# Column words of the edge tiles packed into the row of step words in a graph network's build loop

### What is the reference?

```python
h = relu(layernorm(x))
agg_src  = segment_sum(h[src], dst)
agg_edge = segment_sum(edge_attr, dst)
x = x + relu(concat([h, agg_src, agg_edge]) @ W.T + b)
h = relu(layernorm(x))
# two rounds of the mean over a node's edges
h   = relu((segment_sum(h[src], dst) / max(deg, 1)) @ W1_l + b1 + h @ W1_r)
out = relu((segment_sum(h[src], dst) / max(deg, 1)) @ W2_l + b2 + h @ W2_r)
x = x + out
```

### What was edited?

Of the eight column words of a half, six are used, three for each group of tiles. The set-up now makes one word of the three of a group, low + 128 * (middle + 128 * high), by a matmul with a weighted selection matrix (`col_pack`) in place of plain selection. ScalarE copies these 196 words into the free twelfth word of each quarter of the row of step words, instead of copying two stretches of column words to a row of their own. In the loop TensorE no longer loads column words; it takes the packed word out of the registers that the steps' load filled, and unpacks it with six register operations ahead of each edge group.

```diff
-        tile_words = shared[32:33, 21888:21888 + (NTILE + 2 * TILES_IT) // PAIR].bitcast(I32).rearrange("p (a k) -> p a k", k=TILES_IT)
...
+        col_pack = edge_t[:, 5256:5256 + P // GROUP_TILES]
...
-            for c in range(2):
-                pe.wait_ge(S["diff_taken"], c + 1)
-                for j in range(min(8, TBLK - 8 * c)):
-                    mm = pe.matmul(banks[32:33, c, j * 64:(j + 1) * 64], col_c[:, 8 * c + j:8 * c + j + 1], ident[:, ::PAIR], start=True, stop=True)
-                mm.then_inc(S["rows_up"], 1)
+            for b in range(TBLK):
+                mm = pe.matmul(flat[1][0:1, 256 + b * 16:272 + b * 16], col_c[:, b:b + 1], col_pack, start=True, stop=True)
+            mm.then_inc(S["rows_up"], 1)
...
-                tile_regs = [registers(pe, TILES_IT // PAIR, f"tile{u}_") for u in range(2)]
+                col_regs = [[registers(pe, 4, f"col{u}_{k}_") for k in range(2)] for u in range(2)]
...
-                        def edges(k):
+                        def edges(k, packed):
                             bank = 2 * u + k
-                            col = [0] + [pe.snap(g, donate=True, min_val=0, max_val=EDGE_COLS - SPREAD) for g in tile_regs[u][4 * k + 1:4 * k + 4]]
+                            low, middle, high, rest = col_regs[u][k]
+                            pe.reg_alu(rest, packed, COL_UNIT, ALU.python_divide)
+                            pe.reg_alu(low, rest, -COL_UNIT, ALU.mult)
+                            pe.reg_alu(low, low, packed, ALU.add)
+                            pe.reg_alu(high, rest, COL_UNIT, ALU.python_divide)
+                            pe.reg_alu(middle, high, -COL_UNIT, ALU.mult)
+                            pe.reg_alu(middle, middle, rest, ALU.add)
+                            col = [0] + [pe.snap(g, donate=True, min_val=0, max_val=EDGE_COLS - SPREAD) for g in (low, middle, high)]
...
                         steps(0, at, first_regs[u][HALF:HALF + 2])
-                        pe.load(tile_regs[u], tiles[:, u * 8:u * 8 + 8])
-                        edges(0)
+                        edges(0, first_regs[u][QUART - 1])
                         pe.load(last_regs[u], row[:, 2 * QUART * u + QUART:2 * QUART * (u + 1)])
                         at = slots(last_regs[u][0:HALF])
                         steps(1, at, last_regs[u][HALF:HALF + 2])
-                        edges(1)
+                        edges(1, last_regs[u][QUART - 1])
...
-            for c in range(2):
-                act.wait_ge(S["rows_up"], c + 2)
-                n = min(512, NTILE // PAIR - c * 512)
-                act.activation(tile_words.rearrange("p a k -> p (a k)")[:, c * 512:c * 512 + n], banks[32:33, c, 0:n], ACT.Copy).then_inc(S["words_taken"], 1)
+            quarts = words.rearrange("p a (q k) -> p a q k", k=QUART)
+            act.wait_ge(S["rows_up"], 2)
+            act.activation(quarts[:, :, :, QUART - 1], flat[1][0:1, 256:256 + NGROUP].rearrange("p (a q) -> p a q", q=4), ACT.Copy).then_inc(S["words_taken"], 1)
...
+            link(dve.tensor_scalar(col_pack, ident[:, 3 * PAIR::GROUP_TILES], float(COL_UNIT), None, ALU.mult))
+            link(dve.tensor_tensor(col_pack, col_pack, ident[:, 2 * PAIR::GROUP_TILES], ALU.add))
+            link(dve.tensor_scalar(col_pack, col_pack, float(COL_UNIT), None, ALU.mult))
+            dve.tensor_tensor(col_pack, col_pack, ident[:, PAIR::GROUP_TILES], ALU.add)
```

More of the change, by code:

```diff
@@ L25 @@
 EDGE_COLS = 128
+COL_UNIT = 128
 PER = 7
@@ L582, in message_passing @@
         PER_SLOT = [13, 12, 12, 2]
-        WORDS = 7
+        WORDS = 6
         OUT_STORES = 4 + 4 * LOOPS + 1
@@ L967, in build @@
                     row = words[:, bass.ds(it, 1), :].rearrange("p a k -> p (a k)")
-                    tiles = tile_words[:, bass.ds(it, 1), :].rearrange("p a k -> p (a k)")
                     for u in range(2):
@@ L1135, in _ @@
             act.activation(bases[:, 4:4 + NGROUP], flat[1][64:65, 32:32 + NGROUP], ACT.Copy).then_inc(S["words_taken"], 1)
-            for c in range(2):
-                act.wait_ge(S["rows_up"], c + 2)
-                n = min(512, NTILE // PAIR - c * 512)
-                act.activation(tile_words.rearrange("p a k -> p (a k)")[:, c * 512:c * 512 + n], banks[32:33, c, 0:n], ACT.Copy).then_inc(S["words_taken"], 1)
+            quarts = words.rearrange("p a (q k) -> p a q k", k=QUART)
+            act.wait_ge(S["rows_up"], 2)
+            act.activation(quarts[:, :, :, QUART - 1], flat[1][0:1, 256:256 + NGROUP].rearrange("p (a q) -> p a q", q=4), ACT.Copy).then_inc(S["words_taken"], 1)
             act.wait_ge(S["stats_ready"], 1)
             act.activation(std[:, :], mean_var[:, :, 1], ACT.Sqrt, bias=eps).then_inc(S["std_ready"], 1)
-            act.wait_ge(S["rows_up"], 4)
+            act.wait_ge(S["rows_up"], 3)
             act.activation(ends_row, flat[1][96:97, 0:NDUO], ACT.Copy).then_inc(S["words_taken"], 1)
             steps = banks[0:1, :, :].rearrange("p a c -> p (a c)")[:, 0:NSTEP].rearrange("p (a s) -> p a s", s=STEPS_ROW)
-            quarts = words.rearrange("p a (q k) -> p a q k", k=QUART)
             nines = steps.rearrange("p a (q k) -> p a q k", k=HALF)
@@ L1148, in _ @@
             act.activation(quarts[:, :, :, 0:HALF], nines, ACT.Copy).then_inc(S["words_taken"], 1)
-            act.wait_ge(S["words_taken"], 5)
+            act.wait_ge(S["words_taken"], 4)
             act.sem_inc(S["step_row_taken"], 1)
@@ L1152, in _ @@
             act.activation(quarts[:, :, :, HALF:HALF + 2], nines[:, :, :, PARTS[0][1] - 1::PARTS[1][1] - PARTS[0][1]], ACT.Copy).then_inc(S["words_taken"], 1)
-            act.wait_ge(S["words_taken"], 6)
+            act.wait_ge(S["words_taken"], 5)
             act.sem_inc(S["words_taken"], 1)
@@ L1357, in _ @@
             link(dve.tensor_tensor(col_raw, pair_col, flat[1][:, 16:16 + TBLK], ALU.subtract))
+            dve.tensor_scalar(col_c, col_raw, 0.0, float(EDGE_COLS - SPREAD), ALU.max, ALU.min)
             dve.tensor_tensor(tile_diff, tile_rows, pair_col.unsqueeze(2).broadcast_to([P, TBLK, P]), ALU.subtract).then_inc(S["diff_ready"], 1)
-            link(dve.tensor_scalar(col_c, col_raw, 0.0, float(EDGE_COLS - SPREAD), ALU.max, ALU.min))
             dve.wait_ge(S["weights_up"], 1)
```

### What did one profiled run look like?

One profiled execution on the slowest core, in us unless ns is written; L12 is line 12 of the kernel. 1 busy time (PEld: TensorE's weight loads), 2 busy tenths in 40 slices (PEclk: granted clock), 3 DMA queues, 4 the chain that ended last, 5 costly groups with the idle time before them and its releaser, 6 DMA issues.

```text
span 1575.7 us, 36820 instructions
## 1 busy us (share of the span) xinstructions
PE 1411.5 (90%) x12165; PEld 1257.7 (80%) x12166; DVE 836.2 (53%) x2017; ACT 463.2 (29%) x1425; POOL 656.8 (42%) x767
## 2 busy tenths in 40 slices
PE   5574999999999898898999999899999989999866
PEld 5462999998998888887888877688888868888755
DVE  4856888888888787773355554432222222222111
ACT  0281012345567666663223322211111110000000
POOL 2321000001111111113637777534777755577772
PEclk9796999999999999999999999999999999999988
DMA  5004677878888887886535554555565565566562
GB/s 156 18 22 127 186 206 215 227 226 237 239 246 243 243 246 232 245 243 216 196 105 193 197 179 144 157 192 163 197 204 194 190 175 182 191 222 212 176 173 63
DMA packets 284676, 294.53 MB, mean 187 GB/s; under 512 B 19413, under 2 KB 250016, under 8 KB 284624
## 3 DMA queue, kind: packets, MB, share of 16 engines
q1 hardware_dynamic: 235541, 213.75, 43.1%
q0 software_dynamic: 26016, 69.24, 15.8%
q10 hardware_dynamic: 23067, 10.89, 2.4%
HBM read 245.70 MB, written 48.11 MB: 186 GB/s over the span
## 4 chain that ended last, share of the span: by engine, by line
PE 52%; POOL 24%; issue 11%; ACT 3%; DMA 2%; DVE 1%; ACTq 0%; DVEq 0%; POOLq 0%
POOL shared L820 24%; PE edge_banks L998 19%; PE edge_banks L1035 15%; PE banks L979 10%; PE edge_banks L994 4%; DMA shared<-g_rows,list_src 2%; PE edge_banks L1066 1%; ACT own L1173 1%; PE banks L1053 1%; ACT shared L1210 1%; ACT g_even L1170 0%; PE banks L927 0%; ACT edge_t L1163 0%; POOL edge_t L793 0%; ACT banks L1205 0%
## 5 line engine op out<-in xcount | busy, mean ns | idle before, releaser
L820 POOL DMA_INDIRECT shared<-g_rows,list_src x555 | 541.4, 975 | 275.3 <-issue 170.7
L1035 PE MATMUL edge_banks<-g_even,shared 128*128 128x257 f16 (+1 forms) x3822 | 448.9, 275 | 5.4 <-DMA shared<-counts 4.5
L1035 PEld LDWEIGHTS edge_banks<-g_even,shared 128*128 128x128 fp8e3 x3822 | 374.9, 98 | 65.9 <-issue 4.7
L998 PE MATMUL edge_banks<-shared 128*128 128x128 f32 x2744 | 339.9, 276 | 0.0
L998 PEld LDWEIGHTS edge_banks<-shared 128*128 128x128 f32 x2744 | 323.7, 193 | 0.0
L800 POOL DMA_DIRECT2D counts<-shared x156 | 76.4, 490 | 506.1 <-ACT shared L1210 477.2
L1210 ACT ACTIVATE shared<-banks 128x392 uint16<-128x392 f32 x312 | 153.9, 494 | 292.8 <-PE banks L979 287.1
L1577 DVE SCALAR_TENSOR_TENSOR shared<-edge_banks,shared,own 128x128 f32<-128x128 f32 x98 | 34.4, 351 | 385.6 <-PE edge_banks L1035 336.2
L1035 PE MATMUL edge_banks<-shared 128*128 128x256 f16 x1911 | 226.0, 272 | 0.9 <-DVE own L1559 0.9
L1509 DVE TENSOR_TENSOR shared<-iota,shared 128x3528 f16<-128x3528 f16 x98 | 195.6, 1996 | 47.5 <-PE banks L979 47.2
L1035 PEld LDWEIGHTS edge_banks<-shared 128*128 128x128 fp8e3 x1911 | 185.5, 97 | 31.5 <-DVE own L1559 1.2
(11 more groups left out here) (269 smaller groups left out, 1069.4 us busy)
## 6 DMA issues: line engine op xcount, KB each, us to landing
shared<-in_edge_attr SPq DMA_DIRECT2D x195, 512.0 KB, 4.2
shared<-counts SPq DMA_DIRECT2D x117, 784.0 KB
counts<-shared POOLq DMA_DIRECT2D x156, 196.0 KB, 3.5
shared<-g_rows,list_src POOLq DMA_INDIRECT x555
shared<-hot_rows SPq DMA_DIRECT2D x20, 304.0 KB, 3.7
g_rows<-g_even SPq DMA_DIRECT2D x1, 3136.0 KB, 15.6
g_rows<-shared ACTq DMA_DIRECT2D x49, 64.0 KB
g_rows<-g_even ACTq DMA_DIRECT2D x49, 64.0 KB
```

What stands on the lines that cost most here:

```text
L820: pool.indirect_dma_start(ring_g[k % 2][:, t, 0:2 * D], None, g_rows[r], bass.IndirectOffsetOnAxis(ap=list_src[:, at + t:at + t + 1], axis ...
L998: mm = pe.matmul(edge_wide[bank][:, :, at], ring[:, bank * GROUP_TILES + j, :], hot_dst[u][:, k, (j - 1) * SPREAD:j * SPREAD].unsqueeze(1) ...
L1035: mm = pe.matmul(acc[s][:, 0:wide], stream8[slot][:, order[h], :], G[r % 2][:, order[h], 0:wide], start=h == 0, stop=h == BLOCKS - 1, skip ...
```

### How long did it take before?

| what | value |
|---|---|
| median of 3 runs | 1580.8 us (1579.15 to 1582.48) |
| the profiled execution, its own time | 1577.42 us |
| its span in the profile | 1575.7 us |
| mean granted TensorE clock | 0.965 of full speed |
| TensorE (PE) busy | 1411.5 us, 90% |
| TensorE weight load (PEld) busy | 1257.7 us, 80% |
| VectorE (DVE) busy | 836.2 us, 53% |
| GpSimd (POOL) busy | 656.8 us, 42% |
| ScalarE (ACT) busy | 463.2 us, 29% |

### Faster or slower?

New time over old: 0.9751, so faster.

The changed kernel takes 1541.4 us (median of 4 runs, 1537.33 to 1544.21) against 1580.1 us for the kernel before (1579.15 to 1582.48). The ratio is 0.9751, with a 95% interval of 0.9726 to 0.9776. The profiled execution has a span of 1540.2 us where that of before had 1575.7 us.

A forecast was written before the change was run, and what follows sets the result against it. The prediction took TensorE's matmuls and short stretches of issue to set the build's pace. Of 42 us tied to the column-word load it took 38 us as coming back, giving 1543 us, range 1520 to 1574.

The forecast's parts named there:

- The step of 42 us that could come back: Build, first edge tiles on TensorE: 30.1 us idle plus 12 us of longer matmuls; most should return, 38 us taken.
- The higher figure in the prediction: Build, pair with the column-word load: 3.13 us against 2.58 us undisturbed, 0.55 us more per half row, up to 54 us.
- The estimate of a register operation: TensorE's added register work: at least 12 operations make at most some 0.7 us, so one is at most 60 ns.
- The way to a slower kernel: Costly divisions: 0.3 us stall before each of 196 edge parts plus 0.23 us per restart, 104 us against 54, so 1630 us.
- The new operations just fit behind the 0.77 us of the steps: Before the edge tiles: six old and six new register operations together just fit behind the 0.77 us of count steps.
- Set-up within 2 us either way: Set-up: two row copies traded for one and four small VectorE operations, under 2 us either way.
- Some loss to ScalarE's clearing: Build: some gain may be lost to ScalarE's clearing, on which steps already wait a little; no size given.

### Why was the prediction right?

The prediction of 1543 us, in a range of 1520 to 1574, met 1541.4 us. The direction, the place and the cause of the gain were right. That the size came out within 2 us is in part luck: the terms of the sum were off in both directions and made up for each other.

**The main cause.** The changed kernel is faster because TensorE's sequencer no longer loads eight column words between nine count steps and their edge tiles, which left the array (the part of TensorE that multiplies) idle once per half row, 98 times in the build. In the trace the array's idle time before the first edge tile fell from 30.1 to 1.1 us, and the first tile's matmuls from a mean of 306 to 292 ns. With only a load of eight words put back there (595 ns, now from the row of step words, one of its words used) and everything else of the change kept, the kernel took 1607.1 us against 1545.9 us of the same kernel without it, and the idle time before the first tile was 56.2 us, against 0.9 us. (Both kernels, and the others that were tried, bound the numbers of their waits from below, which by itself cost 4.5 us.) The 61 us are 22 us more than the change had gained, and the unpacking, which stood beside the load here, is 0.23 us, 98 times: 22.5 us.

**The step of 42 us that could come back, of which 38 us were taken.** The total was right: the build shrank by 37.8 us, from 582.4 to 544.6 us. The 42 us were 30.1 us of idle time before the first edge tiles and 12 us of longer matmuls there. Of the idle time 29.0 us came back, of the 12 us only 392 x 14 ns = 5.5 us. Against that, idle time before the steps grew by 5.4 us. The rest of the 37.8 us, 8.7 us, stood in no term of the sum; nearly all of it is that TensorE's other matmuls, no shorter each, overlap more (the union of all busy time fell by 14.3 us, the first tiles' own by 5.6 us). The higher figure in the prediction, 98 times 0.55 us = 54 us from one pair with a gap, was rightly not taken. It counted 0.12 us of longer steps (0.89 and not 0.77 us) as the load's, but such steps stand in the changed kernel too, ahead of a first tile without any gap.

**The estimate of a register operation, at most 60 ns.** It held, but loosely. Six operations, two divisions among them, took 230 ns as one instruction, so 38 ns each. The way to a slower kernel, a division of far greater cost and 1630 us, did not come.

**The new operations just fit behind the 0.77 us of the steps.** They did fit: the idle time before the first edge tiles was 1.1 us in all. But the prediction's way of counting, loads and address operations alone, leaves out part of the sequencer's work. By it, the old load of eight words together with the load of twelve would take 1.80 us and have room behind the 1.81 us of the edge tiles. With the load moved there and nothing packed, the kernel took 1594.0 us, 48 us more than with packed words and no such load; the gap moved ahead of the steps (75.8 us of idle time there, none before the edge tiles). The work behind the edge tiles took 2.34 us at the median.

A rule that needs no such count was read from two kernels (0.65 us of load in one pair of two, 0.84 us in every pair): in each pair of nine steps and eight edge tiles, 2.58 us of array work, the sequencer can do on average about 0.27 us more than its load of twelve words and its addresses, and what is over that is lost. It gave two others ahead of their runs: 1605 us for the load put back, 1607.1 measured, and 1569 us for two loads of four words, 1569.25 measured. It missed the moved load by 11 us. So it is borne out only for work between the steps and their edge tiles. The unpacking, at 0.23 us, is within the 0.27 us; that it costs nothing at all was not measured by itself.

Why spare time in one pair does not help the next can be seen in the traces. In the kernel before and in the changed one, 98% or more of the loads of twelve words start between 0.4 us after and 0.05 us before the array takes the first of the edge tiles that stand ahead of them in the program, and in the changed kernel none starts more than 0.04 us before. A stretch of the kernel with the moved load shows the sequencer held up: from the last register row of an edge group to the sequencer's next row it took 0.4 us in one pair (413.8 to 414.2) and 1.3 us in the next (416.0 to 417.3, with the array at its first edge tile at 417.11), for the same eight tiles. So the sequencer enters each load with at most about one group of edge tiles, 1.8 us of array work, handed over ahead. What sets this limit stays open.

The Trainium skill, page "Advanced Engine Details and Errata", section "Sequencer Loop", says that the sequencer pushes engine instructions into a queue and executes control instructions itself, and that other engine instructions can be read and queued meanwhile. The trace agrees with the queue: the array works on what it has during a load of 0.85 us and goes idle only when the load and what surrounds it last longer. Whether anything is queued during a load, no run here shows.

**Fewer loads.** The change can be described as two loads in place of three per half row, but the count is not what pays. With four loads (12, 4, 12 and 4 words) and no packing at all, the kernel took 1569.25 us, 0.66% less than the kernel before (ratio 0.9914 to 0.9955). With four loads of which two had three words, it took 1655.1 us. The two differ in what a short load takes, 335 and 784 ns.

**Set-up within 2 us either way.** The first step began 2.5 us later in the changed kernel's trace (153.3 and 150.8 us). The unpacked kernels of the experiments began theirs at 152.4, 155.2 and 153.1 us, and the packed ones at 152.1, 152.5 and 152.8 us. The two set-ups can't be told apart by it: the 2.5 us are within the scatter.

**Some loss to ScalarE's clearing.** It did not come: TensorE's waits for it went from 5.1 to 3.6 us over the build. The gain was trimmed elsewhere: idle time before the steps rose by 5.4 us, and its part released by issue from 3.5 to 10.3 us. Some loads of twelve words last well over their median of 0.86 us, and a gap ahead of the steps can follow (0.54 us behind one of 1.46 us). Of 196 such loads 77 took more than 1 us in the changed kernel, and 54 in the kernel before; what stretches them stays open.

### What carries over to other kernels?

Count a sequencer's loads and register work as a resource with a deadline: sum them over each stretch of array work between two loads, and compare with the length of that stretch. The trace shows them as rows of their own (loads, fused register operations). The durations alone are too small a sum, as the moved load showed (1.80 us counted, 2.34 us measured); read the time from the start of a load to the first matmul behind it as well. Where it is over, a few register operations in place of a load pay off. Splitting the load into aligned pieces is less work, but brought only some 9 us here where packing brought 38.

### What did the runs show of the hardware?

- A load of registers from SBUF by TensorE's sequencer took 335 ns for 4 words, 596 ns for 8 and 853 ns for 12 (medians), all from places at a multiple of four words. That is about 64 ns a word over some 80 ns fixed.
- Three words from a place one past a multiple of four took 784 ns, 2.3 times as long as four. Whether the place or the odd number does it was not tried.
- The Trainium skill, page "DMA: Bandwidth & Descriptors", section "Latency and other measured facts", gives about 600 ns as the floor of a tensor load. Here 8 words agree with it at 596 ns, but 4 words took 335 ns, so for this load from SBUF the measurement decides.
- Six register operations with two divisions, fused in one instruction, took 230 ns.
- In the changed kernel no load of twelve words started more than 0.04 us before the array took the first of the eight edge tiles ahead of it, however much time the sequencer had. That the limit is a lead of one such group is read from the starts alone; what sets it was not tried.
